# Gated cross-attention with a routed expert layer: order of loads, warming, first norms, logit scaling and routing groups

**Profile.** How to read it: one execution, slowest core, us unless ns; L and a number is a source line. 1 busy time by engine, 2 the same in 40 slices (tenths; PEclk the granted TensorE clock), 3 DMA queues, 4 the chain that set the end, 5 groups by cost and what they waited for, 6 DMA issues and landing times.

```text
span 116.1 us, 2188 instructions
## 1 busy us (share of the span) xinstructions
PE 104.9 (90%) x745; PEld 96.4 (83%) x746; DVE 54.6 (47%) x212; ACT 27.1 (23%) x82; POOL 38.1 (33%) x81
## 2 busy tenths in 40 slices
PE   4959989999996799999999999999999999999900
PEld 4849969996984689989998999989999899998800
DVE  0549755559387848368670532405325043151210
ACT  5521333221310422413430231302213032220000
POOL 6527822211129824753037600203002030020330
PEclk9999999999999995899999999999999999999999
DMA  2999999999999410379999999999601000010100
GB/s 72 241 341 389 427 419 420 417 416 422 411 427 427 146 43 0 96 161 402 398 390 393 370 323 426 423 429 429 259 35 41 0 20 15 6 40 0 50 6 28
DMA packets 7021, 28.32 MB, mean 244 GB/s; under 512 B 1117, under 2 KB 2911, under 8 KB 4832
## 3 DMA queue, kind: packets, MB, share of 16 engines
q1 hardware_dynamic: 4976, 25.06, 54.3%
q0 software_dynamic: 864, 2.12, 6.5%
q10 hardware_dynamic: 1168, 0.98, 2.6%
HBM read 26.30 MB, written 2.11 MB: 245 GB/s over the span
## 4 chain that ended last, share of the span: by engine, by line
PE 71%; DVE 10%; DMA 5%; POOL 5%; issue 3%; ACT 1%; SPq 1%; ACTq 0%; POOLq 0%; DVEq 0%
PE bank L948 30%; PE bank L957 27%; DMA x<-in_x 5%; PE bank L884 5%; PE bank L866 3%; POOL pick_r L319 2%; PE bank L935 2%; DVE stats L507 1%; POOL mv L307 1%; PE bank L922 1%; DVE x L530 1%; DVE stats L537 1%; POOL out_rows L348 1%; PE bank L875 1%; PE bank L895 1%
## 5 line engine op out<-in xcount | busy, mean ns | idle before, releaser
L948 PE MATMUL bank<-region,w 128*128 128x128 f32 x288 | 36.2, 285 | 0.5 <-ACT region L440 0.5
L948 PEld LDWEIGHTS bank<-region,w 128*128 128x128 f32 x288 | 35.3, 200 | 1.1 <-ACT region L440 0.7
L957 PE MATMUL bank<-w,region 128*128 128x256 f32 x144 | 32.6, 379 | 0.0
L957 PEld LDWEIGHTS bank<-w,region 128*128 128x128 f32 x144 | 26.7, 190 | 3.2
L463 ACT ACTIVATE region<-bank,smalls 128x128 f32<-128x128 f32 x40 | 12.5, 363 | 43.3 <-PE bank L948 43.3
L348 POOL DMA_INDIRECT out_rows<-region,to_row x9 | 8.9, 989 | 40.5 <-DVE region L771 39.8
L755 DVE TENSOR_SCALAR region<-bank,smalls 128x128 f32<-128x128 f32 x32 | 9.8, 346 | 14.3 <-PE bank L948 12.9
L771 DVE SCALAR_TENSOR_TENSOR region<-bank,tg,region 128x256 f32<-128x256 f32 (+1 forms) x9 | 4.4, 484 | 21.1 <-PE bank L957 21.1
L884 PE MATMUL bank<-region,w 125*112 125x264 f32 x48 | 12.2, 389 | 1.2 <-DVE x L524 1.1
L343 POOL DMA_INDIRECT region<-x_rows,from_row x9 | 9.5, 1059 | 11.3 <-DMA region<-x_rows,from_row 7.8
L866 PE MATMUL bank<-xnT,region 128*125 128x120 f32 x96 | 12.0, 274 | 1.2 <-DMA region<-in_ctx 1.2
(11 more groups left out here) (117 smaller groups left out, 89.1 us busy)
## 6 DMA issues: line engine op xcount, KB each, us to landing
w<-in_w1t SPq DMA_DIRECT2D x8, 1024.0 KB, 24.6
w<-in_w2t SPq DMA_DIRECT2D x8, 1024.0 KB, 21.3
region<-in_ctx SPq DMA_DIRECT2D x5, 771.0 KB, 12.5
region<-in_ctx SPq DMA_DIRECT2D x3, 396.0 KB, 7.9
region<-in_ctx SPq DMA_DIRECT2D x3, 375.0 KB, 6.8
b2b<-in_b SPq DMA_DIRECT2D x1, 1024.0 KB, 23.5
x_rows<-x ACTq DMA_DIRECT2D x8, 113.8 KB, 6.7
x<-in_x SPq DMA_DIRECT2D x1, 672.0 KB, 6.2
```

Of the source, the lines that this page charges most:

```text
L948: mm = pe.matmul(hT_ps[k][:, part % 2 * P:(part % 2 + 1) * P], w1[:, e, n * H + part * P:n * H + (part + 1) * P], xgT[:, j % 2, n * P:(n + ...
L957: mm = pe.matmul(y[:, 0:D], hidT[:, q, part, :], w2[:, e, part * D:(part + 1) * D], start=(part == 0), stop=(part == KH - 1))
```

**Timings so far.**

- median of 3 runs: 117.7 us (117.55 to 117.95)
- the profiled execution: its time, its span: 117.91 us, 116.1 us
- PE busy: 104.9 us, 90%
- PEld (weight load): 96.4 us, 83%
- DVE busy (VectorE): 54.6 us, 47%
- ACT busy (ScalarE): 27.1 us, 23%
- POOL busy (GpSimd): 38.1 us, 33%
- DMA: 28.32 MB, mean 244 GB/s
- chain that ended last: PE 71%, DVE 10%, DMA 5%, POOL 5%

**Task.**

```python
# x (8, 112, 256), ctx (8, 375, 256), 8 experts with w1 (1024, 256), w2 (256, 1024), float32
def xattn(x, ctx):                       # per batch
    h = einsum('eth,efh->etf', x, ctx)
    return einsum('etf,efh->eth', gelu_tanh(h), ctx)

x = x + tanh(g_xattn) * xattn(layernorm(x), ctx)
xf = layernorm(x).reshape(-1, 256)
top1 = argmax(xf @ gate_w.T + gate_b)    # one expert for each of 896 tokens
out = zeros
for e in range(8):
    y = relu(xf @ w1[e].T + b1[e]) @ w2[e].T + b2[e]
    out += where(top1 == e, y, 0)
x = x + tanh(g_ffn) * out
```

**Patch.** Loads of x and of the transposed context alternate in the order of use. TensorE's warming products read a tile cleared by VectorE in place of the identity from GpSimd, and are 12 in place of 9. First norms and statistics of x for batches 3 to 7 are spread over the steps of the attention loop. The x logits of batch b+1 are scaled ahead of the sum of batch b. Batches 5 and 6 are routed as one group behind batch 7, and the rank sums stand elsewhere in TensorE's order. The copies that begin expert 0 on ScalarE go one step forward, and of the last picks two are VectorE's.

```diff
--- before.py
+++ after.py
@@ -40,7 +40,7 @@
 RAW = X0 + D
 SL = S + E
 CHUNKS = TOKENS // P
-WARM = 9
+WARM = 12
 AHEAD = 4
 EARLY = 3
 BLOCKS = E + 1
@@ -92,6 +92,7 @@
         x2 = sb("x2", [P, B, ROW + E])
         xnT = sb("xnT", [P, 2, KD * SL])
         g_mean = sb("g_mean", [P, P])
+        still = sb("still", [P, P])
         pick_r0 = sb("pick_r0", [P, B, P], BF16)
         pick_e0 = sb("pick_e0", [P, B, 2, E], BF16)
         stats = sb("stats", [P, 6])
@@ -166,10 +167,10 @@
         y_over_ps = banks[7]
 
         def ranks(b):
-            return {EARLY: banks[6], B - 2: banks[1], B - 1: banks[6]}.get(b, rk_ps)
-
-
-        x_in = [sem("x_in0"), sem("x_in1"), sem("x_in2")]
+            return {3: banks[6], 5: banks[1], B - 1: banks[6]}.get(b, rk_ps)
+
+
+        x_in = [sem("x_in0"), sem("x_in1"), sem("x_in2"), sem("x_in3")]
         small_in, b2_in = sem("small_in"), sem("b2_in")
         cxT_in = [sem("cxT_in0"), sem("cxT_in1"), sem("cxT_in2")]
         cx_in = [sem(f"cx_in{b}") for b in range(B)]
@@ -178,6 +179,7 @@
 
         pool_step = sem("pool_step")
         ident_ok, gmean_ok, consts_ok = sem("ident_ok"), sem("gmean_ok"), sem("consts_ok")
+        still_ok = sem("still_ok")
         tg_ok, veps_ok = sem("tg_ok"), sem("veps_ok")
 
         s1_ok, stats_ok, rstd_ok, xn_ok = sem("s1_ok"), sem("stats_ok"), sem("rstd_ok"), sem("xn_ok")
@@ -235,12 +237,13 @@
                 return sp.dma_start(x2[0:S, b:b + n, X0:RAW], x[:, b:b + n, :])
 
             load_x(0, 1).then_inc(x_in[0], 16)
+            load_context_T(0)
             load_x(1, 1).then_inc(x_in[1], 16)
-            load_x(2, B - 2).then_inc(x_in[2], 16)
-            load_context_T(0)
             load_context_T(1)
+            load_x(2, 1).then_inc(x_in[2], 16)
             load_context_rows(0)
             load_context_T(2)
+            load_x(3, B - 3).then_inc(x_in[3], 16)
             load_context_rows(1)
             load_context_rows(2)
             for b in range(3, B):
@@ -321,23 +324,24 @@
 
             def place():
                 n = B - 1
-                pool.wait_ge(oh_ok, 5)
+                pool.wait_ge(oh_ok, 4)
                 pool.tensor_tensor(pick_e0[0:S, 0:n, :, :], oh[0:S, 0:n, :].unsqueeze(2).to_broadcast([S, n, 2, E]),
                                    idw[0:S, 0:n, :].unsqueeze(3).to_broadcast([S, n, 2, E]), ALU.mult).then_inc(placed, 1)
 
-            for b in range(B):
+            for b in range(5):
                 of_x(b)
-            for b in range(6):
+            for b in range(5):
                 of_x2(b)
+                if b < 3:
+                    of_x(b + 5)
             for b in range(EARLY):
                 pick(b, 1)
-            of_x2(6)
+            for b in range(5, B):
+                of_x2(b)
             for b in range(EARLY, 5):
                 pick(b, 2)
-            of_x2(7)
+            place()
             pick(5, 3)
-            place()
-            pick(6, 4)
 
             def gather(to, idx):
                 return pool.indirect_dma_start(
@@ -447,10 +451,11 @@
                     gelu(b + 1)
                 if b + 2 < B:
                     xnT_copy(b + 2)
+                if b == B - 2:
+                    expert_0()
                 if b >= 1:
                     store_x2(b - 1)
                 if b == B - 1:
-                    expert_0()
                     xgT_copy(0, 0, xg0_ps)
             store_x2(B - 1)
 
@@ -501,7 +506,7 @@
         @block.vector
         def _(dve):
             def stats_x(b):
-                dve.wait_ge(x_in[min(b, 2)], 16)
+                dve.wait_ge(x_in[min(b, 3)], 16)
                 if b >= 1:
                     dve.wait_ge(stats_ok, b)
                 dve.bn_stats(stats[0:S, :], x2[0:S, b, X0:RAW]).then_inc(s1_ok, 1)
@@ -611,68 +616,70 @@
 
             def rank_one(b, group):
                 dve.wait_ge(rk_done, group)
+                dve.wait_ge(rank_ok, group - 1)
                 dve.tensor_tensor_reduce(out=rk[0:S, b, :], in0=ranks(b)[0:S, b * E:(b + 1) * E], in1=oh[0:S, b, :],
                                          scale=1.0, scalar=0.0, op0=ALU.mult, op1=ALU.add,
                                          accum_out=rank[0:S, b:b + 1]).then_inc(rank_ok, 1)
 
-            def place_last():
-                dve.wait_ge(oh_ok, 6)
-                dve.tensor_tensor(pick_e0[0:S, B - 1, :, :], oh[0:S, B - 1, :].unsqueeze(1).to_broadcast([S, 2, E]),
-                                  idw[0:S, B - 1, :].unsqueeze(2).to_broadcast([S, 2, E]), ALU.mult).then_inc(place_last_ok, 1)
-
-            def pick_last():
-                dve.wait_ge(rank_ok, 5)
-                dve.tensor_scalar(pick_r0[0:S, B - 1, :], iota_r[0:S, :], rank[0:S, B - 1:B], None,
+            def place(b):
+                dve.wait_ge(oh_ok, 5)
+                dve.tensor_tensor(pick_e0[0:S, b, :, :], oh[0:S, b, :].unsqueeze(1).to_broadcast([S, 2, E]),
+                                  idw[0:S, b, :].unsqueeze(2).to_broadcast([S, 2, E]), ALU.mult).then_inc(place_last_ok, 1)
+
+            def pick(b, group):
+                dve.wait_ge(rank_ok, group)
+                dve.tensor_scalar(pick_r0[0:S, b, :], iota_r[0:S, :], rank[0:S, b:b + 1], None,
                                   ALU.is_equal).then_inc(pick_last_ok, 1)
 
+            dve.memset(still[:], 0.0).then_inc(still_ok, 1)
             stats_x(0)
+            norm_x(0)
             stats_x(1)
-            norm_x(0)
+            centre_gates(0)
             norm_x(1)
-            centre_gates(0)
             centre_gates(1)
             stats_x(2)
-            stats_x(3)
-            norm_x(2)
-            stats_x(4)
-            norm_x(3)
             dve.wait_ge(tg_ok, 1)
             dve.wait_ge(consts_ok, 11)
             x_logits(0)
-            for b in range(5, B):
-                stats_x(b)
-                norm_x(b - 1)
-            norm_x(B - 1)
+            norm_x(2)
+            stats_x(3)
+            stats_x(4)
 
             for b in range(B):
+                if b + 1 < B:
+                    x_logits(b + 1)
                 add_attention(b)
                 stats_x2(b)
                 join_x2(b)
-                if b + 1 < B:
-                    x_logits(b + 1)
+                if b == 0:
+                    norm_x(3)
                 if 1 <= b <= EARLY:
                     norm_x2(b - 1)
+                if b < 4:
+                    norm_x(b + 4)
+                if b < 3:
+                    stats_x(b + 5)
                 if b == 3:
                     route(0, 3, 1)
                     is_expert_0()
                 if b == 4:
                     route(3, 1, 2)
-                if b == 5:
-                    route(4, 1, 3)
                     skip_room()
                     own_count(0, 3, 1)
                     rank_of(0, 3, 1)
-                if b == 6:
-                    route(5, 1, 4)
-                    own_count(3, 2, 2)
-                    rank_of(3, 2, 2)
-            rank_one(5, 3)
-            route(6, 1, 5)
-            route(7, 1, 6)
-            place_last()
-            rank_one(6, 4)
-            rank_one(7, 5)
-            pick_last()
+                if b == 5:
+                    route(4, 1, 3)
+            route(5, 2, 4)
+            own_count(3, 2, 2)
+            rank_of(3, 2, 2)
+            route(7, 1, 5)
+            place(7)
+            own_count(5, 2, 3)
+            rank_of(5, 2, 3)
+            rank_one(7, 4)
+            pick(7, 4)
+            pick(6, 3)
 
             dve.wait_ge(tok0_done, 1)
             dve.tensor_scalar(from_row0[:], tok0_ps[:, 0:E], -1.0, 0.0, ALU.add, ALU.max).then_inc(rows0_ok, 1)
@@ -926,7 +933,7 @@
             def tokens(b):
                 for n in range(2):
                     mm = pe.matmul(tok0_ps[:, 0:E], pick_r0[0:S, b, :], pick_e0[0:S, b, n, :],
-                                   start=(b == 0 and n == 0), stop=(b == B - 1 and n == 1))
+                                   start=(b == 0 and n == 0), stop=(b == 6 and n == 1))
                 return mm
 
             def turn_block(j, q):
@@ -961,10 +968,11 @@
 
             def keep_warm(n):
                 for _ in range(n):
-                    pe.matmul(sc_ps[1][:, 0:P], ident[:], ident[:], start=True, stop=True)
-
+                    pe.matmul(sc_ps[1][:, 0:P], still[:], still[:], start=True, stop=True)
+
+            pe.wait_ge(still_ok, 1)
+            keep_warm(WARM)
             pe.wait_ge(ident_ok, 1)
-            keep_warm(WARM)
             turn_xn(0)
             pe.wait_ge(gmean_ok, 1)
             pe.wait_ge(small_in, 16)
@@ -972,50 +980,50 @@
                 mm = pe.matmul(gm_ps[:, 0:E], g_mean[:], gw[:, k * E:(k + 1) * E], start=(k == 0), stop=(k == KD - 1))
             mm.then_inc(gm_done, 1)
             keep_warm(1)
-            turn_xn(1)
-            pe.wait_ge(gwc_ok, 2)
+            pe.wait_ge(gwc_ok, 1)
             scores(0)
             x_logits(0)
+            turn_xn(1)
+            keep_warm(1)
```

(31 more changed lines are left out.)

**Forecast.** The change acts on the 44 us before the experts, behind which TensorE is the chain. Gains of 1.1 + 0.7 + 1.5 - 0.2 = 3.1 us led to 114.5 us, between 112.4 and 116.6.

**Outcome.** New time over old: 0.9674, so faster.

The changed kernel took 114.13 us (median of 10 runs, 113.53 to 115.98). The ratio to the kernel before is 0.9674, 95% interval 0.9616 to 0.9731: 3.3% faster, or 3.8 us of 117.7 us. The profiled execution took 114.64 us with a span of 112.8 us, 3.3 us less than before. Executions of one kernel scatter (those of the kernel before from 116.08 to 121.7 us); the ratios use only fast ones, within 1.5% of the fastest, while four of the six experiments' profiles are of slower ones, so the argument compares stretches inside the traces and not their whole lengths.

What follows compares the result with a forecast made beforehand.

Steps and rivals of the forecast that it cites:

- The first scores start 1.1 us earlier: At the start: batch 0's scores no longer wait for transposed context queued behind x; 1.1 us taken, perhaps 0.6 to 1.8.
- The second attention product gains 0.7 us: At 16.39 us: this product waited for VectorE, which did first norms before the sum and scaled logits behind it; 0.7 us.
- The last attention products gain 1.5 us: Last batches: the 1.08 us wait for logit scaling goes, rank sums and VectorE work add some 0.5 us; together 1.5 us.
- The tail behind batch 7 grows by 0.2 us: Batch 7's aggregation to last pick: moved routing and ranks take about as long, later GpSimd picks are charged 0.2 us.
- The clock drop stays in the likeliest case: The 24 instructions at 43.91 us: 1.8 us lost to TensorE's slower clock stays; 35% that the drop goes.
- The strongest way to the other side is 118.6 us: Whole kernel: tail grows 2 us, start gains nothing, clock stays down one more stage for 2 us; 118.6 us.

**Why the prediction was right.**

The forecast was 114.5 us, between 112.4 and 116.6, faster with 0.87. Measured were 114.13 us and a ratio of 0.9674 (0.9616 to 0.9731).

**The main cause** is the pair of reorderings around batches 5 to 7: the logits scaled ahead of the sum, and batches 5 and 6 routed as one group behind batch 7, with the rank sums moved. From the third attention product to the 24 instructions that end expert 0's first layer, the kernel before took 24.20 us and the changed one 21.85 us: 2.35 us of the 3.02 us by which the expert stage begins earlier. With the two reorderings alone in the old kernel this stretch took 21.84 us, and with both and altered loads twice 21.86 us. Undoing only the order of the logits made it 23.64 us, undoing only routing and rank sums 24.12 us, undoing both 24.53 us. So the logits' order alone brings 0.41 us, the grouped routing alone 0.89 us, and both 2.68 us: each opens a way that the other still blocks (each figure from one trace). With the logits behind the sum the last attention product waits 1.53 us for VectorE; with routing in between, VectorE is busy when that product ends, and batch 7's statistics come at 37.16 us in place of 35.85 us.

This share is that of the traces. The execution times do not divide so clearly. With both reorderings undone the kernel was still 1.9 us faster than before (1.0 to 2.7 us), though its 24 instructions began only 0.71 us earlier; in the profiled execution they also took 1.63 us less, by the clock. The reorderings alone took 115.51 us in the middle run, 1.4 us more than the whole change. The compared runs with one or both reorderings undone also had mean granted clocks of 0.981 to 0.998, those of the whole change 0.958 to 0.996, so the ratios rather understate what was lost.

Term by term:

- *The first scores start 1.1 us earlier, since the context no longer waits behind x.* They started 1.47 us earlier, but nothing was left of it at batch 2, whose scores came 0.13 us later. I followed only the load that moved forward. The rows of batch 1 now stood behind x of batches 3 to 7 at the same number of bytes as before, and ScalarE, waiting 1.46 us for them, held the copy for batch 2. With those rows moved ahead the wait was 0.34 us and batch 2's scores came at 13.08 us in place of 13.82 us, and by the third attention product that lead was gone too (18.99 us against 18.97 us), since batch 3's scores then stopped for the load of batch 3's context. When those rows land also varies: with the same queue and both reorderings undone ScalarE copied at 12.67 us in place of 13.33 us, and the third attention product began at 18.60 us, 1.04 us earlier than before.
- *The second attention product gains 0.7 us, as it no longer waits for first norms on VectorE.* From batch 2's scores to this product 1.96 us passed in place of 2.70 us: right. With the norms spread but the logits still scaled behind the sum it was 2.17 us; with the logits ahead and the norms not spread it was 1.85 us, though TensorE was there 1.37 us later. So either part alone brings most of it, and the norms were not the only cause. It is all that remained of the start: 0.67 us at the third product, where 1.1 + 0.7 = 1.8 us was counted. The two terms of the start together were too large by 1.1 us.
- *The last attention products gain 1.5 us.* Batch 7's statistics came 2.89 us earlier, 2.22 us more than the third product: too small by 0.7 us. The wait of 1.08 us and the rank sums between the last two products were counted, and this part was nearly right: from the last but one product to those statistics 3.94 us passed in place of 5.68 us, 1.74 us less. What was missed lies earlier: the rank sums of the first three batches stood behind the fifth attention product and waited there for VectorE; now they stand behind the scores of batch 6 and wait for nothing. From the fifth to the sixth product 3.59 us passed in place of 4.02 us. With routing and rank sums put back it was 4.13 us.
- *The tail behind batch 7 grows by 0.2 us.* From its statistics to the 24 instructions 4.97 us passed in place of 5.10 us, 0.13 us less, although more work stands there: VectorE's waits for rank sums there fell from 1.26 us to 0.50 us. This term was too pessimistic by 0.33 us.
- *The clock drop stays in the likeliest case.* It stayed in the profile: the 24 instructions took 4.20 us, before 4.50 us, and 2.88 us in three of the experiments. 0.3 us of the gain is this. The gain in time moves with it: at a mean granted clock of 0.98 the kernel before took 117.45 to 118.03 us and the changed one 114.00 to 114.64 us, at 0.99 116.08 and 116.31 us against 113.53 and 114.08 us.
- *The strongest way to the other side is 118.6 us.* Its terms do not add up to that: with nothing gained at the start, 1.5 us at the last products, 2 us lost in the tail and 2 us to the clock, 117.7 us become 120.2 us. None of the three happened.

So 3.1 us stood against 3.02 us measured at the same point, but that it came so close is luck, two errors that cancelled: the start was credited with 1.1 us too much, the last batches and the tail with 1.05 us too little.

The start is still worth something that the sum did not have. With only the loads back in the old order the ratio was 0.9858 (0.9743 to 0.9973), 2.2 us more than the whole change: the new order on TensorE turns batch 1 behind the first scores, and TensorE's wait for the context (1.92 us there, 1.47 us with the whole start undone) was followed by a granted clock of 0.57 from 12 to 18 us in the one and 0.79 from 6 to 14 us in the other. The Trainium skill's page "TensorE: Matmul & The Clock Gate", in "HAM oscillation — how this bites in real kernels", describes waits for data, longer ones than these, that bring the slow level back each time. These two traces agree in kind, with shorter waits; the kernel before had a wait of 1.24 us at the same place and kept a clock of 1.00 from 6 to 14 us. So here such a wait came before a fall twice and once not; that it caused the fall was not tested.

**What to carry to other kernels.**

When a load is moved forward, follow what now stands behind others: the gain lasts only to the first consumer whose data did not move. When two orders block the same handover, undoing one at a time overstates each part; a run with both undone and one with both alone show what they are worth. Measure a stretch between two handovers in the trace when times scatter more than the parts in question.

**What the runs showed of the hardware.**

The same 24 instructions, with nearly the same work ahead of them, took 2.88 us (three kernels), 4.20 us (the changed one), 4.50 us (two) and 5.42 us (two), each in one trace. The fall of the clock to its slower level (1.2 in place of 2.4 GHz) stood in another place from trace to trace: in one kernel it stood at the start (the first two scores took 4.46 us in place of 3.09 us) and not at the 24 instructions, in another behind TensorE's last product, where TensorE had no work left for it to slow. The kernels differ too, but the clock also varies with one kernel: among the runs of the changed kernel that the ratio uses the mean granted clock went from 0.958 (115.16 us) to 0.996 (113.61 us).

The first 24 instructions of the changed kernel took 5.29 us, 220 ns each, while 32 of the same shape later took 3.57 us, 112 ns each, though the row of the granted clock shows 9 from the first slice on. The Trainium skill's page "TensorE: Matmul & The Clock Gate" says, in "What's actually happening", that "the default state is throttled, and activity releases the throttle"; these durations agree with it, the row of the granted clock does not show it.
